# Two attention layers behind shared projections: which stores the projections' end waits for, and when the mask's flag is computed

**Trace summary.** How to read it: one execution, slowest core, us unless ns; L and a number is a source line. 1 busy time by engine, 2 the same in 40 slices (tenths; PEclk the granted TensorE clock), 3 DMA queues, 4 the chain that set the end, 5 groups by cost and what they waited for, 6 DMA issues and landing times. The chain is left out here.

```text
span 1934.1 us, 39480 instructions
## 1 busy us (share of the span) xinstructions
PE 1639.1 (85%) x14756; PEld 745.7 (39%) x14756; DVE 1470.9 (76%) x1966; ACT 1251.0 (65%) x1856; POOL 244.4 (13%) x598
## 2 busy tenths in 40 slices
PE   6998599999857987179999999999999999999975
PEld 5665244444434654023333333333333333333324
DVE  3776567766536653489999999999999999999928
ACT  2333176666716651058888888888888888888870
POOL 2444211111141000100000000000000000000004
PEclk9999599999978998579999999999999999999997
DMA  5998455555342221312222222221222222222103
GB/s 161 273 297 231 98 111 108 111 111 111 76 146 70 101 84 33 95 28 39 40 40 40 40 40 40 39 40 38 40 40 40 39 40 39 40 39 40 30 15 96
DMA packets 231845, 151.89 MB, mean 79 GB/s; under 512 B 159749, under 2 KB 205317, under 8 KB 231638
## 3 DMA queue, kind: packets, MB, share of 16 engines
q1 hardware_dynamic: 225366, 133.21, 29.3%
q0 software_dynamic: 6272, 16.00, 2.7%
HBM read 106.21 MB, written 38.70 MB: 75 GB/s over the span
## 5 line engine op out<-in xcount | busy, mean ns | idle before, releaser
L1291 DVE TENSOR_REDUCE a_m_two<-a_psum 128x1 f32<-128x802 f32 (+1 forms) x1280 | 1172.1, 967 | 180.0 <-PE a_psum L1035 168.0
L1178 ACT ACTIVATE a_probs<-a_psum 128x1024 f32<-128x1024 f32 (+2 forms) x1376 | 1042.4, 806 | 273.4 <-PE a_psum L1072 175.9
L1035 PE MATMUL a_psum<-a_keys,a_queries 48*128 48x401 bf16 (+1 forms) x2560 | 491.6, 341 | 154.1 <-DVE a_m_two L1291 99.0
L1084 PE MATMUL a_psum<-a_probs,a_values 128*32 128x256 f32 (+1 forms) x8192 | 557.2, 387 | 0.1
L1072 PE MATMUL a_psum<-a_queries,a_keys 50*128 50x512 bf16 (+1 forms) x1664 | 406.0, 381 | 25.2 <-ACT a_probs L1178 22.0
L1035 PEld LDWEIGHTS a_psum<-a_keys,a_queries 48*128 48x128 bf16 (+1 forms) x2560 | 137.8, 94 | 514.2 <-DVE a_m_two L1291 262.9
L1084 PEld LDWEIGHTS a_psum<-a_probs,a_values 128*32 128x32 f32 (+1 forms) x8192 | 210.9, 109 | 241.5 <-issue 152.4
L1072 PEld LDWEIGHTS a_psum<-a_queries,a_keys 50*128 50x128 bf16 (+1 forms) x1664 | 112.2, 95 | 127.4 <-ACT a_probs L1178 83.6
L1068 PE MATMUL a_psum<-a_queries,a_keys 99*128 99x256 bf16 x768 | 125.8, 277 | 13.9 <-DMA a_queries<-mrows 7.5
L860 POOL COPY a_values<-a_values_in 128x104 f32<-128x104 f32 (+1 forms) x96 | 33.3, 347 | 817.3 <-PE a_psum L1084 789.5
L253 PE MATMUL proj_psum<-proj_w_v,proj_hT 128*128 128x64 f32 (+2 forms) x480 | 95.7, 344 | 0.0
(11 more groups left out here) (122 smaller groups left out, 915.9 us busy)
## 6 DMA issues: line engine op xcount, KB each, us to landing
a_keys<-kp SPq DMA_DIRECT2D x768, 26.0 KB
proj_hT<-in_ctxT SPq DMA_DIRECT2D x16, 800.5 KB, 9.1
mid_mask<-in_mask SPq DMA_DIRECT2D x16, 800.5 KB, 4.3
kp<-proj_pc_k SPq DMA_DIRECT2D x32, 288.0 KB, 4.6
a_keys<-kp SPq DMA_DIRECT2D x32, 288.0 KB
v<-proj_vals POOLq DMA_DIRECT2D x8, 768.0 KB, 4.9
a_keys<-kp SPq DMA_DIRECT2D x32, 192.0 KB
a_queries<-qp SPq DMA_DIRECT2D x32, 192.0 KB
```

The costliest lines, as they stand in the source:

```text
L1035: mm = nc.tensor.matmul(max_psum[:, k % 2, i, 0:fast.W], queries[slot][r0:r1, j, qb * P:(qb + 1) * P], keys[slot][r0:r1, j % KH, k0:k0 + f ...
L1084: mm = nc.tensor.matmul(out_psum[32 * j:32 * j + 32, :], values[G % 2][0:rows, fast.FIRST // P + kb, j % KH, :], probs_ring[0:rows, 2 * kb ...
L1178: nc.scalar.activation(probs_ring[0:rows, halves[0]:halves[-1] + 1, :], buf[0:rows, 0:len(halves), :], ACT.Exp).then_inc(probs_ready, 1)
L1291: dve.tensor_reduce(m_two[:, G % 2, jq, part:part + 1], max_psum[:, k % 2, :, 0:fast.W], AX.XY, ALU.max).then_inc(first_free, 1)
```

**Starting point.**

- time, median of 3: 1931.68 us (1926.3 to 1935.2)
- the profiled execution: 1935.8 us, its span 1934.1 us
- PE busy: 1639.1 us (85%)
- DVE busy: 1470.9 us (76%)
- ACT busy: 1251.0 us (65%)
- POOL busy: 244.4 us (13%)
- 15 to 188 us (projections): PE busy 170.99 of 173.00 us
- 188 to 208.5 us: PE 0.03, DVE 4.76, POOL 10.55 us busy of 20.50
- 208.5 to 226 us: DVE 16.23 us busy of 17.50, granted clock 0.50
- 226 to 533 us (most of layer 0): PE 285.94, ACT 210.90, DVE 203.39 us busy of 307.00
- 820 to 1880 us (most of layer 1): PE 949.43, DVE 948.84, ACT 866.03 us busy of 1060.00

**Reference program.**

```python
h = concat([ctx, x]); q = x @ q_w + q_b; k, v = split(h @ kv_w + kv_b)
a = softmax(where(mask, q @ k.T / 16, -inf)) @ v
y = rmsnorm(a @ out_w + out_b + x); x1 = gelu(y @ w1 + b1) @ w2 + b2 + x
q = x1 @ Wq + bq; k = ctx @ Wk + bk; v = ctx @ Wv + bv          # 8 key heads, 4 queries each
x2 = (softmax(q @ k.T / sqrt(8) + mask1) @ v) @ Wo + bo + x1
return (x2 - mean) * rsqrt(var + eps) * gamma + beta
```

**Change tried.** The projections' end waits for the stores of layer 0's keys and queries alone; those of layer 1's keys and of the values have semaphores of their own, which outlive the block and are waited for before the first load of values (SyncE), before the first exponentials (ScalarE), and at the start of the general program. The flag is computed ahead of the first batch and stored in the second. The tiles that late stores still read are placed first in memory, and `attn_T`, the probabilities and `out_T` lie over them. GpSimd fills slot 3's constant rows behind its constants, VectorE slot 1's alone. The first maxima are turned behind pair NS + 4 = 12 of the lead, where they were turned behind pair 14 in layer 0 and 26 (now 20) in layer 1.

```diff
-        self.STORES = 2 * HALVES + 1 if rest else 2 * HALVES + 2
-        self.POOL_STORES = 0 if rest else len(RUNS) * G0 + 2
+        self.STORES = 2 * HALVES + 1 if rest else 2 * HALVES
+        self.Q_STORES, self.K1_STORES, self.V_STORES = len(RUNS) * G0, 2, 2
...
-    def stores_done(self, eng, i, batches):
+    def early_stored(self, eng, i, batches):
 
         eng.wait_ge(self.stored[i], 16 * self.STORES * batches)
         if not self.rest:
-            eng.wait_ge(self.pool_stored[i], 16 * self.POOL_STORES * batches)
+            eng.wait_ge(self.q_stored[i], 16 * self.Q_STORES * batches)
+
+    def late_stored(self, eng, i, batches):
+
+        if not self.rest:
+            eng.wait_ge(self.k1_stored[i], 16 * self.K1_STORES * batches)
+            eng.wait_ge(self.v_stored[i], 16 * self.V_STORES * batches)
...
-            if not self.rest and b == 0:
+            if not self.rest and b == 1:
                 sp.wait_ge(self.bias_done, 5)
                 sp.dma_start(scratch["bias0"], self.bias0[:]).then_inc(self.bias_stored, 16)
                 sp.dma_start(scratch["bias1"], self.bias1[:]).then_inc(self.bias_stored, 16)
+                sp.wait_ge(self.flag_done, 1)
+                sp.dma_start(scratch["flag0"], self.flag[:]).then_inc(self.bias_stored, 16)
         if not self.rest:
-            sp.wait_ge(self.flag_done, 1)
-            sp.dma_start(scratch["flag0"], self.flag[:]).then_inc(self.bias_stored, 16)
             sp.wait_ge(self.bias_stored, 48)
-        self.all_stored(sp)
+        for i in range(2):
+            self.early_stored(sp, i, B // 2)
...
             pe.wait_ge(self.pads_zero, 2)
+            pe.wait_ge(self.flag_rows, 2)
+            nc.tensor.matmul(self.psum[0:1, 2 * self.PB - 1, 0:1], self.any_row[:], self.ones[:], start=True, stop=True).then_inc(self.flag_sum, 1)
...
-        if not self.rest:
-            pe.wait_ge(self.flag_rows, 2)
-            pe.wait_ge(self.item_read, 2 * B * self.NI)
-            nc.tensor.matmul(self.psum[0:1, 0, 0:1], self.any_row[:], self.ones[:], start=True, stop=True).then_inc(self.flag_sum, 1)
...
+        def inputs_stored(eng):
+
+            if proj:
+                for i in range(2):
+                    proj.late_stored(eng, i, B // 2)
+
...
                 load(0, 0)
                 load(0, 1)
+                inputs_stored(sp)
                 load_values(0, 0)
...
+
+                fast_rows(pool, 3)
...
                 for n in range(fast.LEAD):
                     pair(0, n)
-                    if n == fast.LEAD - 2:
+                    if n == fast.NS + 4:
                         pe.wait_ge(constants, FAST_CONSTS)
                         maxima_rows(0, 0)
...
                 maxima_rows(0, 0)
+                inputs_stored(act)
...
-                for n in (1, 3):
-                    fast_rows(dve, n)
+                fast_rows(dve, 1)
```

More of the change, by code:

```diff
@@ L84, in __init__ @@
         self.NI, self.NV, self.PB, self.STEPS = len(self.items), len(self.values), 4, 4
-        self.STORES = 2 * HALVES + 1 if rest else 2 * HALVES + 2
-        self.POOL_STORES = 0 if rest else len(RUNS) * G0 + 2
+        self.STORES = 2 * HALVES + 1 if rest else 2 * HALVES
+        self.Q_STORES, self.K1_STORES, self.V_STORES = len(RUNS) * G0, 2, 2
         self.WEIGHTS = 4 if rest else 12
         self.psum = tiles.enter_context(nc.psum_tensor(("rest_" if rest else "proj_") + "psum", [P, 8, 512], F32))
+        self.vals = [sb(f"vals{i}", [P, self.nkb, VW], F32) for i in range(2)]
+        if not rest:
+            pc_k1 = [sb(f"pc_k1_{i}", [P, 3, 2, C1], BF16) for i in range(2)]
         self.w = {"k0": sb("w_k0", [P, HALVES, H], F32)}
@@ L94, in __init__ @@
         self.pc = {"k0": [sb(f"pc_k0_{i}", [P, HALVES, 3, self.n0], BF16) for i in range(2)]}
-        self.vals = [sb(f"vals{i}", [P, self.nkb, VW], F32) for i in range(2)]
         self.xf = sb("xf", [P, 4, 512], F32)
@@ L102, in __init__ @@
             self.pc["q0"] = [sb(f"pc_q0_{i}", [P, HALVES, 3, SQ], BF16) for i in range(2)]
-            self.pc["k1"] = [sb(f"pc_k1_{i}", [P, 3, 2, C1], BF16) for i in range(2)]
+            self.pc["k1"] = pc_k1
             self.mask_i = sb("mask_i", [B, SC], I32)
@@ L121, in __init__ @@
         if not rest:
-            self.pool_stored = [sem(f"pool_stored{i}") for i in range(2)]
+            self.q_stored = [sem(f"q_stored{i}") for i in range(2)]
+            self.k1_stored = [sem(f"k1_stored{i}") for i in range(2)]
+            self.v_stored = [sem(f"v_stored{i}") for i in range(2)]
             self.bias_done, self.qbias, self.bias_stored = sem("bias_done"), sem("qbias"), sem("bias_stored")
@@ L139, in items_done @@
         eng.wait_ge(self.item_read, 2 * done)
-    def stores_done(self, eng, i, batches):
+    def early_stored(self, eng, i, batches):
         eng.wait_ge(self.stored[i], 16 * self.STORES * batches)
         if not self.rest:
-            eng.wait_ge(self.pool_stored[i], 16 * self.POOL_STORES * batches)
+            eng.wait_ge(self.q_stored[i], 16 * self.Q_STORES * batches)
[3 more added lines that the diff above has]
+            eng.wait_ge(self.v_stored[i], 16 * self.V_STORES * batches)
     def all_stored(self, eng):
         for i in range(2):
-            self.stores_done(eng, i, B // 2)
+            self.early_stored(eng, i, B // 2)
+            self.late_stored(eng, i, B // 2)
     def sync(self, sp, t, scratch):
@@ L189, in sync @@
                     dst = scratch["kp1"][b].rearrange("g c (i h k) -> h g c i k", h=2, k=C1)[half]
-                    sp.dma_start(dst, self.pc["k1"][b % 2][64 * half:64 * half + 64]).then_inc(self.stored[b % 2], 16)
+                    sp.dma_start(dst, self.pc["k1"][b % 2][64 * half:64 * half + 64]).then_inc(self.k1_stored[b % 2], 16)
             if b + 2 < B:
                 load(b + 2)
-            if not self.rest and b == 0:
+            if not self.rest and b == 1:
                 sp.wait_ge(self.bias_done, 5)
@@ L218, in gpsimd @@
                     pool.dma_start(dst[:, c:c + n, :], self.pc["q0"][b % 2][lo:lo + 64, G // 2, pc:pc + 1, :].to_broadcast([64, n, SQ]))\
-                        .then_inc(self.pool_stored[b % 2], 16)
+                        .then_inc(self.q_stored[b % 2], 16)
             pool.wait_ge(self.val_read, (b + 1) * self.NV)
-            pool.dma_start(scratch["v0"][b, :, SKIP0:, :], self.vals[b % 2][:, SKIP0:, 0:H]).then_inc(self.pool_stored[b % 2], 16)
-            pool.dma_start(scratch["v1"][b], self.vals[b % 2][:, 0:NKB1, H:VW]).then_inc(self.pool_stored[b % 2], 16)
+            pool.dma_start(scratch["v0"][b, :, SKIP0:, :], self.vals[b % 2][:, SKIP0:, 0:H]).then_inc(self.v_stored[b % 2], 16)
+            pool.dma_start(scratch["v1"][b], self.vals[b % 2][:, 0:NKB1, H:VW]).then_inc(self.v_stored[b % 2], 16)
     def tensor(self, nc, pe):
@@ L249, in values @@
                 pe.wait_ge(self.val_read, count - self.PB + 1)
+            if count == self.PB - 1 and not self.rest:
+                pe.wait_ge(self.flag_done, 1)
             at = 0
@@ L279, in scalar @@
                 if b >= 2 and n == 0:
-                    self.stores_done(act, b % 2, b // 2)
+                    self.early_stored(act, b % 2, b // 2)
+                    self.late_stored(act, b % 2, b // 2)
                 if count >= 4:
@@ L299, in vector @@
                               accum_out=self.any_row[:]).then_inc(self.flag_rows, 1)
+            dve.wait_ge(self.flag_sum, 1)
+            dve.tensor_copy(self.flag[:], self.psum[0:1, 2 * self.PB - 1, 0:1]).then_inc(self.flag_done, 1)
         def split(b, n):
@@ L319, in values @@
             if b >= 2 and n == 0:
-                self.stores_done(dve, b % 2, b // 2)
+                self.early_stored(dve, b % 2, b // 2)
+                self.late_stored(dve, b % 2, b // 2)
             dve.tensor_tensor(self.vals[b % 2][:, kb:kb + kbs, c:c + cols],
@@ L330, in vector, with project_inputs @@
                     split(b, n)
[L331 to L338, removed]
+def project_inputs(nc, ctx, t, scratch):
+    with ExitStack() as tiles:
+        proj = Projection(nc, ctx, tiles, False)
         with nc.Block() as block:
@@ L358, in _ @@
                 proj.vector(dve)
+    return proj
 class Plan:
@@ L514, in choose, with attention @@
         short()
-def attention(nc, t, scratch, layer):
+def attention(nc, t, scratch, layer, proj=None):
     L0 = layer == 0
@@ L552, in attention @@
         out_psum = out_bank[:, 0:SQ]
+        probs_ring = sb("probs", [P, max(2 * NPROB, 2 * fast.NKB), 512], F32)
+        out_T = sb("out_T", [P, 2, SQ], F32)
         keys = [sb(f"keys{i}", [P, KH, KEYS], BF16) for i in range(SLOTS)]
@@ L557, in attention @@
         values = [sb(f"values{i}", [P, NKB, KH, 32], F32) for i in range(2)]
-        probs_ring = sb("probs", [P, max(2 * NPROB, 2 * fast.NKB), 512], F32)
         probs = probs_ring[:, 0:2 * NPROB].rearrange("p (u a) n -> p u (a n)", a=2)
@@ L568, in attention @@
```

(11 more changed lines are left out.)

**Outcome.** The kernel needs nearly the same time, 0.36% less.

| | before | after |
|---|---|---|
| median, 10 runs each | 1930.87 us (1926.3 to 1935.2) | 1923.08 us (1920.45 to 1928.4) |
| ratio, 95% interval | | 0.9964 (0.9949 to 0.9978) |
| span of the profiled execution | 1934.1 us | 1919.0 us |
| PE busy | 1639.1 us | 1632.5 us |
| DVE busy | 1470.9 us | 1464.3 us |

By the ratio of the time after to the time before the change is worth 0.36% or 7.0 us (4.2 to 9.8). The two profiled executions differ by 15.1 us, twice as much, so their difference cannot be put down to the change as a whole. It has to be taken apart mark by mark, a mark being an instruction that both traces have.

A forecast was written before the change was run, and what follows sets the result against it. Where the change acts, a chain of waits was taken to bound, not throughput; steady parts by VectorE's reductions and the TensorE exchange. 6.5 - 1 + 2.2 + 1.7 + 2.4 = 11.8 us off 1931.7 gives 1920 us, range 1912 to 1928.

The forecast's parts named there:

- the largest term of the sum: End of the projections: without the flag and late-store waits, GpSimd's first memset of layer 0 comes 6.5 us earlier.
- The block then ends at about 190.4, when kp1 is issued: End of the projections: block ends at kp1's issue, moving layer 0's first memset from 198.27 to about 192, 6.5 us.
- The 1 us given back because the first key loads share the DMA engines with the late stores: Start of layer 0: first key loads share DMA engines with late stores, costing about 1 us of the gain.
- The 1.4 us for the barrier and the flag's load: Between the projections' end and layer 0's first memset: an estimated 1.4 us for barrier and flag load.
- VectorE can start right behind the first pair, another 2.2 us: Start of layer 0: with slot 3 given to GpSimd, VectorE's reductions start right behind the first pair, 2.2 us.
- The turned maxima come back 1.8 us earlier, about 1.7 us more: Behind layer 0's lead: maxima turned two pairs earlier shorten VectorE's 3.36 us idle gap by about 1.7 us.
- Layer 1 has the same gap, which the six pairs cover, 2.4 us: Layer 1's lead: turning the maxima six pairs earlier covers VectorE's 2.42 us gap, about 2.4 us.
- The way to the other side: Late stores, flag or queued loads cancel the gain; steady groups lose 0.4 us in each of 32; near 1940 us; slower 0.04.

**Why the prediction was right in direction and too large in size.**

The forecast was 1920 us, 11.8 us less, with 1912 to 1928 as range; measured were 1923.08 us and a ratio that is worth 7.0 us (4.2 to 9.8). The time lies in the range, the gain was over-forecast by 4.8 us, and its most likely case, faster by over 0.5% with a chance of 0.64, did not come: it was 0.36%. That the time lies in the range although the largest term of the sum gave nothing is owed to the width of the range, not to the mechanism.

**The main cause of the measured outcome is the pair of moves in the leads, not the split of the waits.** (A lead is the score pairs that run ahead of a layer's interleaved work; the moves are that GpSimd instead of VectorE fills slot 3's constant rows, and that the first maxima are turned earlier.) The kernel before with those two moves alone took 0.998 (0.9965 to 0.9996) of its time, which is 3.9 us less; the changed kernel without them took 0.9998 (0.9984 to 1.0011).

*The step that failed: "The block then ends at about 190.4, when kp1 is issued", worth 6.5 us less 1 for contention.* It took SyncE's waits for kp1, the store of layer 1's keys, and for the flag's store as the only thing that ended the projections' block. From SyncE's issue of the last kp1 stores to GpSimd's first memset of layer 0 it is 10.01 us before and 10.29 after. SyncE did leave sooner, 2.4 us behind that issue where it had been 8.5, but GpSimd leaves the block through a drain that lasts until its own values stores are through: in the changed kernel it ended at 191.36 us, 8.0 us behind GpSimd's last DMA instruction and 2.1 us behind the last packet of its queue. At the end of a block in which GpSimd had no DMA of its own, its drain ended 0.07 us behind its last instruction. Before, SyncE's wait and this drain ended at 196.44 and 196.49 us, so removing either one alone could give little. That was shown from both sides. With the last batch's values stores moved to SyncE's queue in the changed kernel, the stretch fell to 4.94 us; with the same move and the old waits it was 8.66 us and the ratio 0.9994 (0.998 to 1.0008). What the 5.35 us of that first run are worth in the time is open: it took 0.9956 (0.9935 to 0.9978) where the change took 0.9964.

The timeline before held a hint: GpSimd's 9.16 us of idle time ahead of that memset were put down to "issue", to nothing that the profile shows, and its last DMA row ended at 189.10 us although that store landed 7.4 us behind its issue.

```profile
187.94 1.17 POOL L222 DMA_DIRECT2D v<-proj_vals  x1
```

The Trainium skill says of such rows in "Perfetto Trace Analysis", section "DMA Instruction — SWDGE (GPSIMD)", that the end which the profiler reports is that of writing the descriptors, not of moving the data. The trace agrees: the row lasts 1.17 us, the landing of the eight stores of this line has a median of 9.7 us.

*The 1 us given back because the first key loads share the DMA engines with the late stores* had no occasion: in the changed kernel kp1 had landed at 190.60 us and the first keys were loaded from 196.65. *The 1.4 us for the barrier and the flag's load* held: from GpSimd's last wait of the block to the memset it is 1.5 us before and 1.4 after.

*"VectorE can start right behind the first pair, another 2.2 us"* held: the stretch from layer 0's first pair of scores to VectorE's first reduction is 2.05 us shorter. *"The turned maxima come back 1.8 us earlier, about 1.7 us more"* held with 1.94 us; VectorE's gap behind the lead fell from 3.36 to 1.43 us. *"Layer 1 has the same gap, which the six pairs cover, 2.4 us"* held with 2.51 us.

These three sum to 6.5 us, near the 7.0 by the ratio. That closeness is partly luck, since the moves alone measured 3.9 us with an interval of 0.8 to 6.8. Two traces of kernels that have the moves show a part given back behind layer 1's lead: with the granted clock at 0.50 for the first 12 us of the interleaved work TensorE was busy 11.95 of 12 us and did 70 matmuls, where the changed kernel's profiled execution had 0.76 and did 89. From the end of the 30th reduction of layer 1 to the start of the 45th those two executions took 17.2 us, where the other four traces have 14.9 to 15.1: 2.3 us are given back. Behind layer 0's lead the clock is at 0.50 too, for 2.2 to 7.9 us in the six traces, and there the next eight reductions took 11.27 us in all three traces with the moves, against 10.79, 9.28 and 11.32 us in the three without, so up to 2 us can go there. The prediction priced the gaps as if the work behind them ran at the same clock. How often an execution of the changed kernel falls into the one or the other was not measured, and whether the split of the waits and the early flag add anything to the two moves (0.9964 against 0.998, intervals that overlap) stays open.

*The way to the other side*, that the late stores still hold the end and the order in the steady groups gets worse, was half of what happened. The stores did hold the end, through a wait that is in no line of the kernel. The steady parts stayed as they were, as the forecast had it: from the 45th to the last of layer 1's 1024 reductions it is 997.3 us before and 997.1 after, and from layer 0's first reduction behind the lead to its last 292.8 and 293.2.

The two profiled executions differ by 15.1 us, and it would be wrong to credit that to the change. 5.79 us of it were there before the projections ended. Full clock was first granted at 30.05 us before and at 18.53 after, so TensorE worked 14.7 and 3.6 us at the lower level, where four matmuls took 2.02 us instead of 1.08; by an estimate from these times that makes about 5.2 us, and in the execution before TensorE also started 0.4 us later. About 3 us more lie between layer 0's last reduction and layer 1's first, a stretch that took 280.8 to 287.1 us over six traces, with no order between those with the change and those without.

**What to carry to other kernels.**

Before a wait is removed at the end of a block, list what every engine still does there, its drain included: here GpSimd, which had issued stores of its own (on the queue that the profile calls software), left only when they were through, 1.5 to 2.2 us behind their last packet. Two waits that end together are worth their price only together, so price the second with the first gone. To let stores trail into the next stage, issue them from a queue whose engine is free to leave: with the values stores on its queue and the old waits gone, SyncE left 0.4 us behind its last issue, and the last store landed 3.8 us after that.

And where a change is smaller than the spread of one kernel's executions, compare the two traces by stretches between marks (instructions that both have), not by their spans.

**What the runs showed of the hardware that was not expected.**

GpSimd's drain at the end of the projections ended 1.5 to 2.2 us behind the last packet of its queue in six traces of six. With two values stores issued last, it ended 7.3 to 8.1 us behind its last DMA instruction. SyncE, with hardware transfers under way, drained in 0.05 us in three traces.

The time at which TensorE's full clock is first granted differs widely between these kernels, although the work ahead of it is nearly the same. Apart from the flag's one matmul, TensorE starts at 14.9 to 15.6 us in all six traces and is busy without a gap from there to the rise. The clock rises at 30.05, 25.05 and 23.87 us in the three traces with the flag's matmul last, at 18.53, 22.97 and 22.97 in the three with it first, that is after 3.6 to 14.7 us of busy time. The projections then keep that distance: their 780th matmul comes at 181.3 us where the clock rose at 30.05 and at 175.5 where it rose at 18.53. If the rise varies as much between executions of one kernel, which no run shows, these 5.8 us are more than half of the 8.9 us between the fastest and slowest of ten runs of the kernel before. Whether the early flag matmul plays a part can't be told from three traces each: all three rises with it are earlier than all three without, but 22.97 and 23.87 lie close together, and the kernel with the early flag and without the moves took 0.9998 (0.9984 to 1.0011).

At layer 0's branch on the loaded flag GpSimd's first memset comes 1.2 to 1.3 us behind the start of the flag's load, and VectorE's 4.6 to 5.2 us behind GpSimd's.
